# Running sums of three edge stages: stored in full by SyncE, in place of 14 captures a stage by GpSimd

## The chip, the cores and the metric

One core of one Trainium2 chip runs the whole program. The metric is the device time of one execution in microseconds (us). Engines are called by their names in the profile: PE (TensorE), DVE (VectorE), ACT (ScalarE), POOL (GpSimd), SP (SyncE). SP computes nothing here: it issues plain DMA transfers. POOL issues the indirect ones (a row of a table in DRAM for each of 128 partitions, by an index). A transfer that "lands" has raised its semaphore.

## The reference

Two graph blocks on 50,000 nodes and 50,000 edges, with edges sorted by destination node `dst`. First three layers of

```
agg = segment_sum(h[src], dst)            # sum over the edges that end in a node
h   = relu(layernorm((agg + h) / (deg + 1) @ W + b))   # the third layer has no norm
```

then a residual (`x + h`) with a layer norm, and then two attention convolutions, whose sums over a node's edges are of the same kind. All is float32; a row has 128 features.

## The kernel before

Edges are laid out so that partition p holds EC = 392 edges in sequence. A unit is J = 7 edges of each partition (7 x 128 rows of 512 B, 448 KB), and there are NU = 56 units. Every stage runs over the units in order. The stages that matter are `sage_phase` for layer 1 (890 to 1515 us of the profile; its rows have 132 numbers, and it also makes the edge features), `sage_phase` for layer 2 (1530 to 2112 us) and `resid_phase` (2128 to 2752 us). Each is followed by a short fix stage (`layer_fix_phase`, `resid_fix_phase`), and there is a barrier between stages.

In a unit u of such a stage:

- POOL gathers 7 x 128 rows of the nodes at the edges' sources into slot u % 8 of the ring `R` (`indirect_dma_start`, L830 or L1267, seven instructions).
- DVE waits for them, and makes running sums within each node's run of edges, row by row (L913 or L1330, seven instructions that each need the one before), takes the last of each run (L917, L919, or L1333, L1335), and raises the semaphore `xe`. Norms follow (L943 to L951, or L1337 to L1346).
- ACT and PE transpose, multiply by weights, and copy out. SP loads `L`, `V` and others ahead and stores the outputs.

A node whose edges cross from one partition to the next has a sum that is broken at the border. The fix stage mends those: for each partition it needs the running sum at the last edge of its first node (`head`), adds the carried part from the partitions before (`carry` times `tail`), and redoes the row. Which unit holds that edge differs by partition. So, since the ring is overwritten, POOL makes a *capture* every CHUNK = 4 units: one indirect transfer (L815, L1252) that could write each partition's four units of `R` to the table `cap`, and does write them only for the partitions whose edge lies in this chunk (the index `cap_i` sends the others out of bounds). There are 14 captures in a stage. The order on POOL is written out by hand:

```
for u in range(NU):
    if u >= RING:
        if u % CHUNK == 0:
            pool.wait_ge(*captured(u // CHUNK - 2))
        pool.wait_ge(s["xe"], u - RING + 2)
    if u >= RING - 1 and u % CHUNK == CHUNK - 1:
        capture(u // CHUNK - 1)
    ... seven gathers
capture(NU // CHUNK - 1)
```

A capture of chunk k waits until DVE has raised `xe` for the first unit behind the chunk, since that unit's first sum reads the chunk's last row.

SP runs through a list per unit, also written out: in layer 2 `load(k+3)`, `load_x(k-3)`, `store(k-5)`, `store_with_x(k-6)`; in the residual `load(k+3)`, `store_x1(k)`, `store_h(k-2)`, `store_products(k-4)`; each waits on a semaphore of its own.

Of the kernel before, what the change touches and what calls it, by code (L numbers as in the profile page):

```python
# [14 lines left out]
P = 128  # L15
# [5 lines left out]
W0COLS = 132  # L21
# [5 lines left out]
RING = 8  # L27
CHUNK = RING // 2
# [736 lines left out]
def sage_phase(nc, st, layer, table, self_e, out_t):  # L765
# [8 lines left out]
              "ea", "ey", "eo", "o2", "tx"]  # L774
             + [f"{n}{k}" for n in ("ld", "st", "sx", "lv") for k in range(4)] + [f"{n}{k}" for n in ("ms", "es") for k in range(EB)])
    s = fresh_semaphores(nc, st, names)
# [4 lines left out]
    landed = lambda u: (rows_in[u % RING].sem, came[u % RING] + 16 * J * (u // RING + 1))  # L781
    held = [c.n for c in st.caught]
    captured = lambda k: (st.caught[k % 2].sem, held[k % 2] + 16 * (k // 2 + 1))
    index = st.src_i if embed else st.gl_i

    with ExitStack() as ctx:
# [21 lines left out]
        @block.gpsimd  # L808
        def _(pool):
            def capture(k):  # L810
                cap = st.cap0 if embed else st.cap
                pool.wait_ge(s["xe"], min(CHUNK * k + CHUNK + 1, NU))
                pool.sem_inc(s["fence"], 1)
                chunk = R[:, CHUNK * (k % 2):CHUNK * (k % 2 + 1), :, :]
                nc.gpsimd.indirect_dma_start(cap[:, :], bass.IndirectOffsetOnAxis(st.cap_i[:, k:k + 1], 0),  # L815
                                             chunk.rearrange("p u j d -> p (u j d)"), None, bounds_check=P - 1,
                                             oob_is_err=False).then_inc(st.caught[k % 2].sem, 16)
                st.caught[k % 2].n += 16

            for u in range(NU):  # L820
                if u >= RING:
                    if u % CHUNK == 0:
                        pool.wait_ge(*captured(u // CHUNK - 2))
                    pool.wait_ge(s["xe"], u - RING + 2)
                if u >= RING - 1 and u % CHUNK == CHUNK - 1:
                    capture(u // CHUNK - 1)
                pool.sem_inc(s["fence"], 1)
                for j in range(J):
                    t = u * J + j
                    nc.gpsimd.indirect_dma_start(R[:, u % RING, j, :], None, table[:, :],  # L830
                                                 bass.IndirectOffsetOnAxis(index[:, t:t + 1], 0)
                                                 ).then_inc(rows_in[u % RING].sem, 16)
                    rows_in[u % RING].n += 16
            capture(NU // CHUNK - 1)
            for k in (NU // CHUNK - 2, NU // CHUNK - 1):
                pool.wait_ge(*captured(k))

        @block.sync
        def _(sp):
# [33 lines left out]
            for k in range(NU + 6):  # L873
                if k + AHEAD < NU:
                    load(k + AHEAD)
                if embed and 1 <= k <= NU:
                    load_message(k - 1)
                if not embed and 3 <= k < NU + 3:
                    load_x(k - 3)
                if 5 <= k < NU + 5:  # L880
                    store(k - 5)
                if embed and 5 <= k < NU + 5:
                    store_e(k - 5)
                if not embed and k >= 6:
                    store_with_x(k - 6)
            for slot in range(OB):
# [238 lines left out]
def layer_fix_phase(nc, st, layer, self_e, out_t):  # L1125
# [3 lines left out]
    with ExitStack() as ctx:  # L1129
        sb = lambda n, sh, d=F32: ctx.enter_context(nc.sbuf_tensor(f"{n}_{st.phase}", sh, d))  # L1130
        head = sb("head", [P, W0COLS])
        own_row = sb("own_row", [P, P])
# [8 lines left out]
        def _(pool):  # L1141
            cap = st.cap0 if aux_in else st.cap
            width = W0COLS if aux_in else P
# [73 lines left out]
def resid_phase(nc, st):  # L1217
# [4 lines left out]
             + [f"ld{k}" for k in range(LB)] + [f"sa{k}" for k in range(AB)] + [f"sc{k}" for k in range(CB)]  # L1222
             + [f"so{k}" for k in range(OB)])
    s = fresh_semaphores(nc, st, names)
# [3 lines left out]
    landed = lambda u: (rows_in[u % RING].sem, came[u % RING] + 16 * J * (u // RING + 1))  # L1228
    held = [c.n for c in st.caught]
    captured = lambda k: (st.caught[k % 2].sem, held[k % 2] + 16 * (k // 2 + 1))  # L1230

    with ExitStack() as ctx:
# [13 lines left out]
        @block.gpsimd  # L1246
        def _(pool):
            def capture(k):
                pool.wait_ge(s["xe"], min(CHUNK * k + CHUNK + 1, NU))
                pool.sem_inc(s["fence"], 1)  # L1250
                chunk = R[:, CHUNK * (k % 2):CHUNK * (k % 2 + 1), :, :]
                nc.gpsimd.indirect_dma_start(st.cap[:, :], bass.IndirectOffsetOnAxis(st.cap_i[:, k:k + 1], 0),  # L1252
                                             chunk.rearrange("p u j d -> p (u j d)"), None, bounds_check=P - 1,
                                             oob_is_err=False).then_inc(st.caught[k % 2].sem, 16)
                st.caught[k % 2].n += 16

            for u in range(NU):
                if u >= RING:
                    if u % CHUNK == 0:
                        pool.wait_ge(*captured(u // CHUNK - 2))  # L1260
                    pool.wait_ge(s["xe"], u - RING + 2)
                if u >= RING - 1 and u % CHUNK == CHUNK - 1:
                    capture(u // CHUNK - 1)
# [7 lines left out]
            capture(NU // CHUNK - 1)  # L1271
            for k in (NU // CHUNK - 2, NU // CHUNK - 1):
                pool.wait_ge(*captured(k))

        @block.sync
        def _(sp):
# [5 lines left out]
            def store_x1(u):  # L1282
                sp.wait_ge(s["xe"], u + 1)
                sp.dma_start(edge_unit(st.x1e, u), A[:, u % AB, :]).then_inc(sa[u % AB], 16)

            def store_h(u):
# [11 lines left out]
            for k in range(NU + 4):  # L1298
                if k + AHEAD < NU:
                    load(k + AHEAD)  # L1300
                if k < NU:
                    store_x1(k)
                if 2 <= k < NU + 2:
                    store_h(k - 2)
                if k >= 4:
                    store_products(k - 4)
            for k in range(AB):
                sp.wait_ge(sa[k], 16 * (NU // AB))
# [132 lines left out]
def resid_fix_phase(nc, st):  # L1441
    s = fresh_semaphores(nc, st, ["c", "fence", "step", "sd", "ve", "x1", "h", "tp", "ht", "y", "o"])
    with ExitStack() as ctx:
# [8 lines left out]
        def _(pool):  # L1452
            for to, table, width, index in ((head, st.cap, P, st.head_i), (own_row, st.t2x, P, st.fix_self)):
                frm = table.rearrange("p (t d) -> (p t) d", d=P) if table is st.cap else table
                nc.gpsimd.indirect_dma_start(to[:, :], None, frm[:, :], bass.IndirectOffsetOnAxis(index[:, 0:1], 0)
                                             ).then_inc(got.sem, 16)
                got.n += 16
# [664 lines left out]
def build(nc, a, out):  # L2122
# [15 lines left out]
    st.t1, st.t2, st.hx, st.c1 = (dram(n, [NR, P]) for n in ("t1", "t2", "hx", "c1"))  # L2138
    st.xe, st.t2x, st.x1e, st.vj = (dram(n, [NR, P]) for n in ("xe", "t2x", "x1e", "vj"))
    st.q1e, st.sk1e, st.q2e = (dram(n, [NR, P]) for n in ("q1e", "sk1e", "q2e"))  # L2140
# [5 lines left out]
    with ExitStack() as ctx:  # L2146
# [28 lines left out]
        semaphore = lambda n: ctx.enter_context(nc.semaphore(n))  # L2175
        st.pool = [semaphore(f"phase_sem{i}") for i in range(48)]
        st.rows_in = [Landings(semaphore(f"rows_in{i}")) for i in range(RING)]
# [55 lines left out]
```

## Time and profile before

| | us |
|---|---|
| median of three runs (lowest, highest) | 4859.37 (4853.61, 4865.46) |
| the profiled execution, its own time | 4870.35 |
| span of the profiled execution, first to last instruction | 4868.6 |
| DVE busy in it | 3641.1 (75%) |
| PE busy | 3188.5 (65%) |
| POOL busy | 2935.4 (60%) |
| ACT busy | 1760.9 (36%) |

The profiled execution took 11 us more than the median of the runs, and about 2 us lie around its span. Three of the seventeen stages are changed inside, some 1,820 us of the span together. Each row of the profile gives an engine, the line of the kernel, the operation with the tiles it writes and reads, a count, the busy time, and behind a bar how long the engine stood idle just before, and what ended that.

### The profile page before, as it was taken

Reading aid. Unit: us, or ns where it says so; the run is one execution under the profiler, and the core shown is the slowest. Engines: PE = TensorE matmul, PEld = TensorE weight load, DVE = VectorE, ACT = ScalarE, POOL = GpSimd, SP = SyncE. Lnnn points to the kernel's source line nnn. Section 1 sums busy time; section 2 is a strip of 40 time slices with the busy share of each in tenths; the row PEclk is TensorE's granted clock in tenths of the full one; section 3 lists DMA queues with packets and bytes.
Section 4 is the critical chain, followed back from the end, with each engine's and each line's share of the span. In section 5 each row is a group of like instructions: output and inputs, shape, how many; then the busy total and the mean of one; then the engine's idle time right before and its main releaser. Section 6 shows DMA issues by size and latency. Waiting matters only on the chain. (4 is left out here: it accounts for less than half of the span.)

```text
span 4868.6 us, 50687 instructions
## 1 busy us (share of the span) xinstructions
PE 3188.5 (65%) x13590; PEld 2125.1 (44%) x13590; DVE 3641.1 (75%) x7455; ACT 1760.9 (36%) x4721; POOL 2935.4 (60%) x2865
## 2 busy tenths in 40 slices
PE   1817778488883666637778688882886888365552
PEld 0205556366663444424444344442663444254441
DVE  5968889699993888857777366668994676777773
ACT  0006777588883555534444311111440111011110
POOL 0017777576663777757777477770006777267776
PEclk9958999799997555557777677786886787665555
DMA  3117787577774777757777466663995766265552
GB/s 119 39 47 225 254 259 256 171 251 247 249 238 136 229 234 234 227 169 270 260 270 268 169 201 201 204 192 140 378 339 171 210 202 196 75 232 182 182 183 76
DMA packets 542130, 995.91 MB, mean 205 GB/s; under 512 B 148367, under 2 KB 302807, under 8 KB 540782
## 3 DMA queue, kind: packets, MB, share of 16 engines
q1 hardware_dynamic: 442870, 805.40, 49.9%
q0 software_dynamic: 98976, 187.28, 13.4%
q8 instruction: 110, 1.80, 0.2%
q14 instruction: 174, 1.43, 0.1%
HBM read 544.99 MB, written 585.83 MB: 232 GB/s over the span
## 5 line engine op out<-in xcount | busy, mean ns | idle before, releaser
L1685 PE MATMUL psB<-w,hsT 128*128 128x256 f32 x1568 | 566.8, 488 | 0.0
L1745 POOL DMA_INDIRECT out<-C,node_i x392 | 424.9, 1084 | 228.4 <-issue 117.0
L1620 DVE TENSOR_TENSOR KV<-psB,E 128x512 f32<-128x512 f32 x448 | 277.1, 620 | 326.4 <-PE psB L1685 326.2
L1267 POOL DMA_INDIRECT R<-t,gl_i x392 | 437.6, 1116 | 122.9 <-issue 117.0
L830 POOL DMA_INDIRECT R<-t,gl_i x392 | 409.9, 1046 | 122.8 <-issue 116.8
L582 POOL DMA_INDIRECT R<-in_x,xidx_i x392 | 390.1, 995 | 147.9 <-issue 119.3
L830 POOL DMA_INDIRECT R<-t,src_i x392 | 387.0, 987 | 149.1 <-issue 114.9
L1554 POOL DMA_INDIRECT H<-hx,gl_i x392 | 387.0, 987 | 119.6 <-issue 119.3
L1554 POOL DMA_INDIRECT H<-c,gl_i x392 | 385.1, 982 | 119.5 <-issue 119.2
L1660 ACT ACTIVATE hsT<-psA 128x512 f32<-128x512 f32 x224 | 115.0, 543 | 920.3 <-PE psA L1671 918.3
L1070 PE MATMUL psA<-ident,X 128*128 128x128 f32 x784 | 164.9, 373 | 399.9 <-DVE X L951 287.3
L1685 PEld LDWEIGHTS psB<-w,hsT 128*128 128x128 f32 x1568 | 321.0, 230 | 147.9 <-issue 81.8
L913 DVE SCALAR_TENSOR_TENSOR R<-R,cont 128x128 f32<-128x128 f32 x782 | 276.1, 353 | 130.1 <-DMA R<-t,gl_i 95.2
L1878 ACT ACTIVATE hT<-psA 128x512 f32<-128x512 f32 x224 | 115.1, 543 | 596.5 <-PE psA L1907 594.3
L1920 PE MATMUL psB<-w,hT 128*128 128x128 f32 x1568 | 326.6, 368 | 0.0
L1083 PE MATMUL psB<-w,hT 128*128 128x128 f32 x1568 | 314.4, 357 | 0.0
L1429 PE MATMUL psB<-w,hT 128*128 128x256 f32 x784 | 313.6, 531 | 0.0
L1070 PEld LDWEIGHTS psA<-ident,X 128*128 128x128 f32 x784 | 123.5, 189 | 429.8 <-DVE X L951 302.2
L1920 PEld LDWEIGHTS psB<-w,hT 128*128 128x128 f32 x1568 | 272.7, 260 | 63.9 <-issue 53.0
L1671 PE MATMUL psA<-ident,H 128*128 128x128 f32 x784 | 147.0, 345 | 224.3 <-DMA H<-c,gl_i 113.4
L1083 PEld LDWEIGHTS psB<-w,hT 128*128 128x128 f32 x1568 | 262.4, 251 | 63.3 <-issue 63.0
L1824 DVE SCALAR_TENSOR_TENSOR R<-R,cont 128x128 f32<-128x128 f32 x782 | 275.0, 352 | 17.9
(392 smaller groups left out, 7661.2 us busy)
## 6 DMA issues: line engine op xcount, KB each, us to landing
t<-O SPq DMA_DIRECT2D x112, 448.0 KB
edge_emb<-E SPq DMA_DIRECT2D x112, 448.0 KB
E<-edge_emb SPq DMA_DIRECT2D x112, 448.0 KB, 5.1
vj<-KV SPq DMA_DIRECT2D x112, 448.0 KB
V<-vj SPq DMA_DIRECT2D x112, 448.0 KB, 6.3
t<-O SPq DMA_DIRECT2D x56, 462.0 KB, 2.8
xe<-R SPq DMA_DIRECT2D x56, 448.0 KB
t0e<-O SPq DMA_DIRECT2D x56, 448.0 KB, 3.5
```

Of the source, the lines that this page charges most:

```text
L582: nc.gpsimd.indirect_dma_start(R[:, u % ring, j, :], None, x[:, :], bass.IndirectOffsetOnAxis(st.xidx_i[:, t:t + 1], 0)).then_inc(rows_in[ ...
L830: nc.gpsimd.indirect_dma_start(R[:, u % RING, j, :], None, table[:, :], bass.IndirectOffsetOnAxis(index[:, t:t + 1], 0)).then_inc(rows_in[ ...
L913: own.mark(nc.vector.scalar_tensor_tensor(row, before, st.cont[:, t:t + 1], row, ALU.mult, ALU.add))
L1070: ins = nc.tensor.transpose(psA[:, 2 * (u % slots) + h, j * P:(j + 1) * P], X[:, u % NB, (lo + j) * P:(lo + j + 1) * P], st.ident[:, :])
L1083: ins = nc.tensor.matmul(bank[:, j * P:(j + 1) * P], hT[:, u % 2, (lo + j) * P:(lo + j + 1) * P], st.w[layer][:, :], start=False, stop=(j ...
L1267: nc.gpsimd.indirect_dma_start(R[:, u % RING, j, :], None, st.t2[:, :], bass.IndirectOffsetOnAxis(st.gl_i[:, t:t + 1], 0)).then_inc(rows_i ...
L1429: ins = nc.tensor.matmul(bank[:, j * 2 * P:(j + 1) * 2 * P], hT[:, u % 2, (lo + j) * P:(lo + j + 1) * P], st.w4[:, 0, 2 * P:4 * P], start= ...
L1554: nc.gpsimd.indirect_dma_start(H[:, v % KB, j, :], None, table[:, :], bass.IndirectOffsetOnAxis(st.gl_i[:, t:t + 1], 0)).then_inc(rows_in[ ...
L1620: nc.vector.tensor_tensor(KV[:, v % VB, lo:lo + n, :, :], psB[:, b, 0:n * 2 * P].rearrange("p (j c d) -> p j c d", c=2, d=P), E[:, v % QB, ...
L1685: ins = nc.tensor.matmul(bank[:, j * 2 * P:(j + 1) * 2 * P], hsT[:, v % 2, (lo + j) * P:(lo + j + 1) * P], st.w4[:, conv, 0:2 * P], start= ...
L1745: nc.gpsimd.indirect_dma_start(out[:, :], bass.IndirectOffsetOnAxis(st.node_i[:, t:t + 1], 0), C[:, u % OB, j * P:(j + 1) * P], None, boun ...
L1920: ins = nc.tensor.matmul(bank[:, j * P:(j + 1) * P], hT[:, u % 2, (lo + j) * P:(lo + j + 1) * P], weights, start=False, stop=(j == n - 1))
```

## The change

The captures go from the three stages, with the waits for them. In their place SP stores all of a unit's running sums, 448 KB, from the ring to a new table `sums` in DRAM, once `xe` says that the unit is done; a ring slot may be gathered into again when its store has landed (`kept`) and `xe` has come as before. The three fix stages gather `head` from `sums`, by the index `fix_self` that they use already for their own row. The two weighted stages of the attention keep their captures.

```diff
         @block.gpsimd
         def _(pool):
-            def capture(k):
-                cap = st.cap0 if embed else st.cap
-                pool.wait_ge(s["xe"], min(CHUNK * k + CHUNK + 1, NU))
-                pool.sem_inc(s["fence"], 1)
-                chunk = R[:, CHUNK * (k % 2):CHUNK * (k % 2 + 1), :, :]
-                nc.gpsimd.indirect_dma_start(cap[:, :], bass.IndirectOffsetOnAxis(st.cap_i[:, k:k + 1], 0),
-                                             chunk.rearrange("p u j d -> p (u j d)"), None, bounds_check=P - 1,
-                                             oob_is_err=False).then_inc(st.caught[k % 2].sem, 16)
...
             for u in range(NU):
                 if u >= RING:
-                    if u % CHUNK == 0:
-                        pool.wait_ge(*captured(u // CHUNK - 2))
+                    pool.wait_ge(kept[u % RING], 16 * (u // RING))
                     pool.wait_ge(s["xe"], u - RING + 2)
-                if u >= RING - 1 and u % CHUNK == CHUNK - 1:
-                    capture(u // CHUNK - 1)
...
-            capture(NU // CHUNK - 1)
-            for k in (NU // CHUNK - 2, NU // CHUNK - 1):
-                pool.wait_ge(*captured(k))
...
+            def keep_sums(u):
+                sp.wait_ge(s["xe"], u + 1)
+                sp.dma_start(edge_unit(st.sums, u).rearrange("p (j d) -> p j d", d=P), R[:, u % RING, :, 0:P]
+                             ).then_inc(kept[u % RING], 16)
...
                 if not embed and 3 <= k < NU + 3:
                     load_x(k - 3)
+                if 1 <= k <= NU:
+                    keep_sums(k - 1)
                 if 5 <= k < NU + 5:
                     store(k - 5)
```

In `resid_phase` the same, with `keep_sums(k)` right behind `store_x1(k)`. In the fix stages:

```diff
-            nc.gpsimd.indirect_dma_start(head[:, 0:width], None, cap[:, :].rearrange("p (t d) -> (p t) d", d=width),
-                                         bass.IndirectOffsetOnAxis(st.head_i[:, 0:1], 0)).then_inc(got.sem, 16)
+            nc.gpsimd.indirect_dma_start(head[:, :], None, st.sums[:, :],
+                                         bass.IndirectOffsetOnAxis(st.fix_self[:, 0:1], 0)).then_inc(got.sem, 16)
```

POOL at the end of layer 2, as a difference (`-` before, `+` after; `R` is the ring, `cap` the capture table; ISA and branch rows are the change of stage):

```order
-L830 DMA R<-t,gl_i 128x128 x28
-L815 DMA cap<-R,cap_i 128x3584
-L830 DMA R<-t,gl_i 128x128 x7
-L815 DMA cap<-R,cap_i 128x3584
-L786 UNCONDITIONAL_BRANCH
+L807 UNCONDITIONAL_BRANCH
+L816 DMA R<-t,gl_i 128x128 x392
+L785 UNCONDITIONAL_BRANCH
 L66 ISA
```

The stage's 392 gathers now stand in one row with nothing between them; the pair of rows x28 and capture stood there twelve times before, behind a first x49.

SP in the middle of layer 2 before, one unit and the start of the next (`t` is the layer's input and output table, `t2x` its scaled output):

```order
L859 DMA t<-O 128x896
L863 DMA t2x<-O_5 128x896
L843 DMA L<-t 128x896
L855 DMA V<-xe 128x896
L859 DMA t<-O 128x896
```

and after:

```order
L847 DMA t<-O 128x896
L851 DMA t2x<-O_5 128x896
L826 DMA L<-t 128x896
L838 DMA V<-xe 128x896
L842 DMA sums<-R 128x896
```

A fifth transfer stands behind the two loads and ahead of the stores. In layer 1 it is written as `128x7x128`, seven pieces of 512 B a partition, because a row of that ring has 132 numbers; in layer 2 and the residual it is one piece of 3,584 B.

SP in the middle of the residual after the change (five transfers a unit before, without the `sums` row):

```order
L1254 DMA L<-t2x 128x896
L1258 DMA x1e<-A 128x896
L1262 DMA sums<-R 128x896
L1267 DMA hx<-C 128x896
L1272 DMA q1e<-O 128x896
L1272 DMA sk1e<-O 128x896
```

The new store stands right behind the one that waits for the same `xe`.

## Rows read from the trace of the kernel before

**Rows 1.** Busy time by stretch: layer 1, layer 2, residual, weighted stage's middle.

```profile
890.00:1510.00 620.00, 465.05 (x2464) 364.97 (x2464) 536.94 (x1064) 512.40 (x839) 401.15 (x406) 0.88 0.72 229
1540.00:2110.00 570.00, 335.32 (x1288) 250.17 (x1288) 455.59 (x784) 283.87 (x728) 418.76 (x400) 0.56 0.71 223
2140.00:2750.00 610.00, 454.72 (x1400) 256.83 (x1400) 455.10 (x728) 277.82 (x1176) 448.94 (x398) 0.72 0.73 250
3400.00:3600.00 200.00, 160.28 (x927) 121.76 (x927) 197.07 (x608) 83.86 (x162) 9.93 (x10) 0.89 1.00 378
```

**Rows 2.** POOL by line: captures in layer 1; layer 2; residual; score stage's gathers.

```profile
L815 POOL DMA_INDIRECT cap<-R,cap_i x14 | 14.2, 1011 | 60.8 <-issue 40.4 <-DVE X L919 20.3
L830 POOL DMA_INDIRECT R<-t,gl_i x386 | 404.2, 1047 | 117.7 <-issue 115.3 <-DVE X L919 1.8 <-DMA cap<-R,cap_i 0.6
L815 POOL DMA_INDIRECT cap<-R,cap_i x14 | 15.0, 1073 | 11.4 <-DVE X L919 7.5 <-issue 4.0
L1267 POOL DMA_INDIRECT R<-t,gl_i x384 | 429.9, 1120 | 117.0 <-issue 114.9 <-DVE A L1335 1.8 <-DMA cap<-R,cap_i 0.3
L1252 POOL DMA_INDIRECT cap<-R,cap_i x14 | 19.1, 1366 | 12.2 <-DVE A L1335 8.3 <-issue 4.0
L1554 POOL DMA_INDIRECT H<-hx,gl_i x392 | 387.0, 987 | 119.6 <-issue 119.3
```

**Rows 3.** Who waited: DVE for gathers, in layer 1, layer 2, residual.

```profile
DVE gl_i L901 <- DMA R<-t,src_i: 28.0, 3, 23.9
DVE R L913 <- DMA R<-t,gl_i: 95.2, 41, 17.7
DVE R L1330 <- DMA R<-t,gl_i: 120.2, 47, 16.5
```

**Rows 4.** POOL's first and last gather of layer 2, then of the residual (timeline).

```profile
1532.03 0.97 POOL L830 DMA_INDIRECT R<-t,gl_i  x1 [3.59 <-POOLq L67]
...
2078.15 0.95 POOL L830 DMA_INDIRECT R<-t,gl_i  x1 [0.30 <-issue]
...
2129.82 0.99 POOL L1267 DMA_INDIRECT R<-t,gl_i  x1 [3.70 <-POOLq L67]
...
2707.56 1.06 POOL L1267 DMA_INDIRECT R<-t,gl_i  x1 [0.30 <-issue]
```

**Rows 5.** DVE's starts of two units in layer 2 (timeline).

```profile
1704.35 2.74 DVE L913 SCALAR_TENSOR_TENSOR R<-R,cont 128x128 f32<-128x128 f32 x7 [1.45 <-DMA R<-t,gl_i]
...
1713.20 2.71 DVE L913 SCALAR_TENSOR_TENSOR R<-R,cont 128x128 f32<-128x128 f32 x7 [0.24 <-DMA R<-t,gl_i]
```

**Rows 6.** Residual: a long capture on POOL, and DVE at that time (timelines).

```profile
2405.95 1.89 POOL L1252 DMA_INDIRECT cap<-R,cap_i  x1 [0.30 <-issue]
...
2405.86 1.09 DVE L1341 SCALAR_TENSOR_TENSOR C<-total,A 128x896 f32<-128x896 f32 x1
```

**Rows 7.** Durations of layer 2's gathers in ns: least, median, most.

```profile
L830 POOL DMA_INDIRECT R<-t,gl_i x386: 940/944/1865, 1539.5 to 2078.2; - x193
```

**Rows 8.** Who SP waited for in layer 2.

```profile
SPq L863 <- DVE O L936: 396.7, 52, 13.6
```

**Rows 9.** Plain stores, KB each, median us from issue to landing (the page's DMA view).

```profile
hx<-C SPq DMA_DIRECT2D x56, 448.0 KB, 2.8
t0e<-O SPq DMA_DIRECT2D x56, 448.0 KB, 3.5
```

**Rows 10.** DMA queues as packets, MB, share: layer 2; residual (q1 SP's, q0 POOL's).

```profile
q1 hardware_dynamic: 31559, 100.56, 53.4%
...
q1 hardware_dynamic: 39543, 126.03, 57.7%
q0 software_dynamic: 14336, 26.07, 15.5%
```

**Rows 11.** Two captures in a row in the middle of layer 1 (timeline of POOL).

```profile
1152.71 1.01 POOL L815 DMA_INDIRECT cap<-R,cap_i  x1 [3.86 <-issue]
...
1193.76 1.01 POOL L815 DMA_INDIRECT cap<-R,cap_i  x1 [3.86 <-issue]
```

More of the change, by code:

```diff
@@ L781, in sage_phase @@
     landed = lambda u: (rows_in[u % RING].sem, came[u % RING] + 16 * J * (u // RING + 1))
-    held = [c.n for c in st.caught]
-    captured = lambda k: (st.caught[k % 2].sem, held[k % 2] + 16 * (k // 2 + 1))
+    kept = [s[f"rs{k}"] for k in range(RING)]
     index = st.src_i if embed else st.gl_i
@@ L885, in _ @@
                     store_with_x(k - 6)
+            for slot in range(RING):
+                sp.wait_ge(kept[slot], 16 * (NU // RING))
             for slot in range(OB):
@@ L1222, in resid_phase @@
              + [f"ld{k}" for k in range(LB)] + [f"sa{k}" for k in range(AB)] + [f"sc{k}" for k in range(CB)]
-             + [f"so{k}" for k in range(OB)])
+             + [f"so{k}" for k in range(OB)] + [f"rs{k}" for k in range(RING)])
     s = fresh_semaphores(nc, st, names)
@@ L1228, in resid_phase @@
     landed = lambda u: (rows_in[u % RING].sem, came[u % RING] + 16 * J * (u // RING + 1))
-    held = [c.n for c in st.caught]
-    captured = lambda k: (st.caught[k % 2].sem, held[k % 2] + 16 * (k // 2 + 1))
+    kept = [s[f"rs{k}"] for k in range(RING)]
     with ExitStack() as ctx:
@@ L1247, in _ @@
         def _(pool):
[L1248 to L1255, printed above, removed]
             for u in range(NU):
                 if u >= RING:
-                    if u % CHUNK == 0:
-                        pool.wait_ge(*captured(u // CHUNK - 2))
+                    pool.wait_ge(kept[u % RING], 16 * (u // RING))
                     pool.wait_ge(s["xe"], u - RING + 2)
-                if u >= RING - 1 and u % CHUNK == CHUNK - 1:
-                    capture(u // CHUNK - 1)
                 pool.sem_inc(s["fence"], 1)
@@ L1270, in _ @@
                     rows_in[u % RING].n += 16
-            capture(NU // CHUNK - 1)
-            for k in (NU // CHUNK - 2, NU // CHUNK - 1):
-                pool.wait_ge(*captured(k))
         @block.sync
@@ L1284, in store_x1, with keep_sums @@
                 sp.dma_start(edge_unit(st.x1e, u), A[:, u % AB, :]).then_inc(sa[u % AB], 16)
+            def keep_sums(u):
+                sp.wait_ge(s["xe"], u + 1)
+                sp.dma_start(edge_unit(st.sums, u), R[:, u % RING, :, :].rearrange("p j d -> p (j d)")
+                             ).then_inc(kept[u % RING], 16)
             def store_h(u):
@@ L1306, in _ @@
                     store_products(k - 4)
+            for slot in range(RING):
+                sp.wait_ge(kept[slot], 16 * (NU // RING))
             for k in range(AB):
@@ L1452, in _ @@
         def _(pool):
[L1453 to L1455 removed]
+            for to, table, width, index in ((head, st.sums, P, st.fix_self), (own_row, st.t2x, P, st.fix_self)):
+                nc.gpsimd.indirect_dma_start(to[:, :], None, table[:, :], bass.IndirectOffsetOnAxis(index[:, 0:1], 0)
                                              ).then_inc(got.sem, 16)
@@ L2138, in build @@
     st.t1, st.t2, st.hx, st.c1 = (dram(n, [NR, P]) for n in ("t1", "t2", "hx", "c1"))
-    st.xe, st.t2x, st.x1e, st.vj = (dram(n, [NR, P]) for n in ("xe", "t2x", "x1e", "vj"))
+    st.xe, st.t2x, st.x1e, st.vj, st.sums = (dram(n, [NR, P]) for n in ("xe", "t2x", "x1e", "vj", "sums"))
     st.q1e, st.sk1e, st.q2e = (dram(n, [NR, P]) for n in ("q1e", "sk1e", "q2e"))
@@ L2175, in build @@
         semaphore = lambda n: ctx.enter_context(nc.semaphore(n))
-        st.pool = [semaphore(f"phase_sem{i}") for i in range(48)]
+        st.pool = [semaphore(f"phase_sem{i}") for i in range(56)]
         st.rows_in = [Landings(semaphore(f"rows_in{i}")) for i in range(RING)]
```

8 lines of the change are left out of this document (3 added, 5 removed).

## The prediction

> **What bounds the kernel now.** The change touches three stages, so I read the table by stretch first [rows 1]. Its columns are the stretch, its length, the busy time of PE, PE's weight loads, DVE, ACT and POOL, then PE's granted clock, the DMA engines' busy share and GB/s. No engine fills any stretch, so the share of busy time does not say who sets the pace. The views of who waited and of POOL's lines do.
>
> Layer 1: DVE is busy 537 of 620 us [rows 1] and waits only 28.0 us for gathers, 23.9 of it once, for the first unit [rows 3]. POOL meanwhile stands idle 60.8 us ahead of its 14 captures [rows 2]: it reaches each capture and has to wait for DVE. So DVE sets the pace and POOL has time to spare.
>
> Layer 2: DVE waits for gathers 95.2 us, in 41 of 56 units [rows 3]. POOL's 386 gathers in the stretch are busy 404.2 us, and 115.3 of the 117.7 idle us ahead of them are "issue" [rows 2], that is 0.30 us between one and the next. It waits for nobody. From the first gather's start to the last one's end are 2078.15 + 0.95 - 1532.03 = 547.1 us [rows 4], 9.77 a unit. DVE's own work for a unit is shorter: two unit starts stand 8.85 us apart with 0.24 of waiting between [rows 5], so 8.6. POOL sets the pace, and DVE follows with 1.2 us of slack a unit.
>
> Residual: the same picture. DVE waits 120.2 us in 47 units [rows 3], POOL's idle time is issue again [rows 2], and its gathers take 2707.56 + 1.06 - 2129.82 = 578.8 us [rows 4], 10.34 a unit.
>
> **The captures removed.** 13 of 14 stand ahead of a stage's last gather. The fourteenth waits 7.5 us (8.3 in the residual) for DVE behind it [rows 2], while DVE, ACT and SP are still at the last units: it holds nobody. In layer 2 the captures are busy 15.0 us, less one plain capture of 1.0, and their issue time is 4.0 [rows 2]: 18.0 us. In the residual 19.1 - 1.0 + 4.0 = 22.1 us [rows 2]. A plain capture takes 1.01 [rows 2] and some take 1.89 [rows 6]; gathers stretch the same way, from a median of 0.944 to 1.865 [rows 7]. The long capture shown lies over a wide DVE operation, L1341 [rows 6]. If the stretch belongs to the moment and not to the instruction, a gather that stands there will take it over, and then only 13 x (1.01 + 0.30) = 17.0 us are sure. I take 18 for layer 2 and, between 17.0 and 22.1, 19 for the residual. In layer 1 the captures (14.2 us busy) lie in POOL's spare time: 0. Sum of this part: -37 us.
>
> POOL writes its descriptors by software, and the page SBUF — State Buffer of the Trainium skill ("Who interferes with whom") says that a DMA issued by POOL is held up while DVE holds the port pair they share, that SP's never is, but also that two-input tensor operations of DVE should not hold up descriptor writing. The row shown is a scalar_tensor_tensor with two inputs beside a long capture, so here the trace seems not to bear out the last part. By the page's rule a capture would have been 1.01 always and the saving 17.0 a stage, which is my sure part.
>
> **The waits.** A gather into a slot now waits for `kept` of the unit eight before, and for `xe` of the unit seven before, as it did. SP issues that store at the end of the DVE iteration at the latest, since it stands at L863 for 396.7 us of the stage, waiting for DVE's last product [rows 8]. It lands 2.8 us later in one piece, 3.5 us in pieces of 512 B [rows 9]. POOL needs it six units, some 58 us, later. Price 0; if every store were to land only after 60 us, POOL would run at SP's pace. Behind that wait on POOL are only the next gathers. On SP the new store's wait for `xe` is one that the load just ahead of it, or the store of `x1e`, has already passed. It adds one issue to a list that stands still most of the time. Behind it stand the output stores, whose buffers are three or four units deep. Price 0. At the end of a stage SP waits for `kept` too, but the last sums are stored well ahead of its last output. POOL runs further ahead in layer 1, where nobody waits for it: 0. The fix stages gather from another table by the same kind of instruction: 0.
>
> **The DMA traffic added.** 56 x 448 KB a stage, 25.7 MB, 77 MB in all. What it costs in time of the 16 DMA engines: in layer 2 SP's queue took 53.4% of 570 us for four such transfers a unit, 5.44 us or 1.36 each; in the residual 57.7% of 610 us for five, 6.29 us or 1.26 each [rows 10]. I take 1.26 for one more. The residual then needs 6.29 + 1.26 and for the gathers 15.5% of 610 us over 56 units, 1.69 [rows 10]: 9.2 us of a unit that will last (578.8 - 19)/56 = 10.0. Layer 2 needs 0.71 x 570/56 + 1.26 = 8.5 [rows 1] of (547.1 - 18)/56 = 9.45. Both fit, the residual with 8% to spare. Layer 1 needs 0.72 x 620/56 = 8.0 [rows 1] and a store in pieces of 512 B. No row prices that in engine time: at 1.26 it is 9.2, at double that 10.5, of a unit of 10.25 (captures stand four units, 1193.76 - 1152.71 = 41 us, apart [rows 11]). The 512 B stores land in 3.5 us against 2.8 [rows 9], nearer to the first end, so it fits: 0, with 0.25 x 56 = 14 us as the other end. In bytes, the residual needs 7 x 458,752 B in 10.0 us, 321 GB/s; between 3400 and 3600 us this core moves 378 GB/s with its DMA engines 100% busy [rows 1].
>
> The page HBM Reference of the Trainium skill ("Specifications") gives about 358 GB/s as a core's effective share of HBM, more when alone. 321 is under it too, but the rows' 378 shows that the share is no limit here; by 358 the seven transfers take 9.0 us, and the sum stays.
>
> Transfers will still land later when the engines are fuller. In the run of a stage that costs nothing, because DVE has slack to catch up. At its end the last gather's landing is waited for in full. I add 1.5 us for each of the two POOL-bound stages: +3.
>
> **Sum.** -37 + 3 = -34 us. On the profiled execution's span that is 4868.6 to 4835. It took 11 us more than the median of the runs, 4859.4, from which -34 gives **4825 us**.
>
> **Rivals.** (a) *Gathers take over the gain.* The mean gather is 0.987 us in the score stage, 1.047 in layer 2, 1.120 in the residual [rows 2], for the same 128 rows. Should it grow by 0.045 in both stages, 784 x 0.045 = 35 us are lost: 4860, the same. For it: the fuller stage has the longer gathers. Against it: layer 1's share is 0.72, the residual's 0.73 [rows 1], so fullness hardly differs among them, and the stretch seems to be DVE's doing, whose work does not change. (b) *Gathers get shorter.* If the new rhythm falls well between DVE's wide operations and layer 2 goes to 0.987 (-24) and the residual to 1.05 (-27), less what DVE's 8.6 a unit cuts off, about 35 more are gained: 4790. (c) *DMA becomes the bound, slower than before.* The mixed traffic of gathers and stores has gone at 250 GB/s on the mean of the residual [rows 1], and the 378 have almost no gathers in them. If the mixture cannot pass 290 GB/s, a residual unit takes 3.21 MB/290 = 11.1 us in place of 10.34: +41, with layer 2 (2.75 MB in 9.5 us) still -18 and +3 at the ends: 4885. It decides at 311 GB/s, where the residual's unit is as long as before. (d) *Layer 1 alone becomes DMA-bound* by the pieces of 512 B: +14, 4839.
>
> **How the numbers follow.** A measurement of this kernel can tell about 0.2%, 10 us, from no change. Forecast (4808 to 4843) 0.62; (a) 0.10; (b) 0.11; (c) 0.09; (d) 0.08. Faster: 0.62 + 0.11 + 0.08 = 0.81. Same: 0.10. Slower: 0.09. The range goes from 4798, which takes in the near half of (b), to 4856, which takes in (d) and a part of (a): 0.8 and a little more.
>
> **What would show it.** In the changed kernel's profile: gathers of layer 2 from first start to last end in 529 us and of the residual in 560, with 0.30 between them all and no idle time on `kept`; DVE's waits for gathers shorter by about the same 18 and 19 us; mean gather 1.03 to 1.06 and 1.10 to 1.14; the three stretches at 0.80 to 0.93 of DMA share, with the rate in the residual over 300 GB/s in its middle; layer 1's unit still 10.25 us; captures gone from all three. The prediction is wrong if the gathers' mean grows, if POOL waits for `kept` or `xe` in layer 2 or the residual, if DVE waits for gathers in layer 1's middle, or if the DMA share stands at 1.

## The result, and the profile after

| | us |
|---|---|
| before, median of 4 runs (lowest, highest) | 4859.77 (4853.61, 4865.46) |
| after, median of 4 runs (lowest, highest) | 4820.68 (4812.40, 4822.11) |
| ratio, 95% interval | 0.9916 [0.9899, 0.9933] |
| after, the profiled execution and its span | 4820.89, 4819.2 |

The change makes the kernel 0.84% faster, some 41 us (33 to 49 by the interval); 4825 us had been forecast. The two profiled executions lie 49.4 us apart in their spans (4868.6 and 4819.2), since the one of before was 11 us over its median and the one of after lies on it.

First the stages, from the start of a stage's first gather to that of the next stage's, worked out from POOL's timeline in both traces:

| stage | before | after | first to last gather before | after | mean gather before | after |
|---|---|---|---|---|---|---|
| layer 1 | 641.6 | 639.8 | 559.7 | 517.3 | 0.987 | 0.994 |
| layer 2 | 597.8 | 578.4 | 547.1 | 526.0 | 1.046 | 1.038 |
| residual | 641.9 | 615.6 | 578.8 | 555.1 | 1.116 | 1.112 |

They give -1.8, -19.4 and -26.3, together -47.5 us: the gain lies in the two stages where POOL set the pace. Most of it, 40 us, is captures and their issue gaps; the gathers' own time fell by 3.0 and 1.7 us too. In layer 1 POOL's gathers now run ahead (517.3 for 559.7) and the stage ends as it did.

POOL's timeline at the start and end of the gathers of layer 2 and of the residual, with the fetch of `head` behind each, answers to [rows 4]:

```profile
1530.49 0.98 POOL L816 DMA_INDIRECT R<-t,gl_i  x1 [3.65 <-POOLq L67]
...
2054.72 1.81 POOL L816 DMA_INDIRECT R<-t,gl_i  x1 [0.30 <-issue]
2092.49 0.94 POOL L1134 DMA_INDIRECT head<-sums,fix_self  x1 [35.97 <-SPq L1121]
...
2108.92 0.99 POOL L1244 DMA_INDIRECT R<-t,gl_i  x1 [3.75 <-POOLq L67]
...
2663.08 0.94 POOL L1244 DMA_INDIRECT R<-t,gl_i  x1 [0.30 <-issue]
2706.90 0.94 POOL L1436 DMA_INDIRECT head<-sums,fix_self  x1 [42.87 <-SPq L1425]
```

POOL by line, the same two stages (answers to [rows 2]):

```profile
L816 POOL DMA_INDIRECT R<-t,gl_i x392 | 406.9, 1038 | 122.8 <-issue 119.2 <-POOLq L67 3.7
L1244 POOL DMA_INDIRECT R<-t,gl_i x392 | 435.9, 1112 | 122.9 <-issue 119.2 <-POOLq L67 3.7
```

Between 392 gathers there is nothing but 391 gaps of 0.30: POOL waits neither for `kept` nor for `xe`. The sums fit to a tenth: 435.9 + 119.2 = 555.1 in the residual. Before it was 437.6 of gathers, 18.1 of captures ([rows 2], less the last) and 123.1 of gaps. So 18.1 and 3.9 us went with the captures and 1.7 us with the gathers' mean.

DVE's waits for gathers in the two stages (us, times, longest), and the table by stretch with the columns of [rows 1]:

```profile
DVE R L905 <- DMA R<-t,gl_i: 76.8, 46, 17.8
...
DVE R L1312 <- DMA R<-t,gl_i: 96.7, 40, 16.7
```

```profile
890.00:1510.00 620.00, 436.93 (x2464) 336.26 (x2464) 536.61 (x1064) 515.02 (x839) 389.45 (x392) 0.94 0.87 270
1540.00:2085.00 545.00, 332.87 (x1288) 248.94 (x1288) 454.95 (x782) 281.94 (x723) 399.48 (x385) 0.57 0.85 276
2120.00:2700.00 580.00, 436.81 (x1398) 246.57 (x1398) 454.19 (x726) 276.96 (x1175) 427.37 (x383) 0.75 0.86 305
```

DVE waits 18.4 and 23.5 us less than in [rows 3], for the same 455 us of work. The DMA engines' share rose from 0.71 to 0.73 to 0.85 to 0.87, the rate by 41 to 55 GB/s.

### The profile page after: what moved, and what is told of

It reads as the page before. It is cut to its first block and busy times, and to the rows that moved or that the text cites. A ratio compares the mean times of both kernels' runs of the same rounds, so it can differ in the third digit from the quotient of the medians.

```text
span 4819.2 us, 50735 instructions
## 1 busy us (share of the span) xinstructions
PE 3143.5 (65%) x13590; PEld 2088.0 (43%) x13590; DVE 3642.7 (76%) x7455; ACT 1762.5 (37%) x4721; POOL 2883.0 (60%) x2823
## 5 line engine op out<-in xcount | busy, mean ns | idle before, releaser
L1726 POOL DMA_INDIRECT out<-C,node_i x392 | 423.3, 1080 | 226.3 <-issue 117.9
L1601 DVE TENSOR_TENSOR KV<-psB,E 128x512 f32<-128x512 f32 x448 | 277.7, 621 | 323.8 <-PE psB L1666 323.3
L1244 POOL DMA_INDIRECT R<-t,gl_i x392 | 435.9, 1112 | 122.9 <-issue 119.2
L816 POOL DMA_INDIRECT R<-t,gl_i x392 | 406.9, 1038 | 122.8 <-issue 119.2
L582 POOL DMA_INDIRECT R<-in_x,xidx_i x392 | 391.6, 999 | 147.9 <-issue 119.3
L1062 PE MATMUL psA<-ident,X 128*128 128x128 f32 x784 | 154.0, 354 | 408.0 <-DVE X L943 269.6
```

What stands on the lines that cost most here:

```text
L582: nc.gpsimd.indirect_dma_start(R[:, u % ring, j, :], None, x[:, :], bass.IndirectOffsetOnAxis(st.xidx_i[:, t:t + 1], 0)).then_inc(rows_in[ ...
L1601: nc.vector.tensor_tensor(KV[:, v % VB, lo:lo + n, :, :], psB[:, b, 0:n * 2 * P].rearrange("p (j c d) -> p j c d", c=2, d=P), E[:, v % QB, ...
L1726: nc.gpsimd.indirect_dma_start(out[:, :], bass.IndirectOffsetOnAxis(st.node_i[:, t:t + 1], 0), C[:, u % OB, j * P:(j + 1) * P], None, boun ...
```

## The experiments

Each ratio is against the kernel before in the same job, with its 95% interval; "us against after" is worked out from ratios, times 4860.

| run | time | ratio | against after |
|---|---|---|---|
| no captures, no stores | 4838.31 | 0.9908 [0.9893, 0.9923] | -4 |
| captures and stores | 4884.18 | 1.0005 [0.9994, 1.0017] | +43 |
| stores twice | 4845.97 | 0.9923 [0.9912, 0.9935] | +3 |
| captures twice, no stores | 4927.00 | 1.0078 [1.0062, 1.0093] | +79 |
| layer 1 as before | 4818.42 | 0.9924 [0.9907, 0.9941] | +4 |
| wide two-input operations halved | 4740.99 | 0.9762 [0.9750, 0.9775] | -75 |
| reductions halved | 4786.42 | 0.9855 [0.9832, 0.9879] | -30 |
| small operation before | 4783.63 | 0.9845 [0.9826, 0.9863] | -35 |
| small operation behind | 4820.53 | 0.9922 [0.9904, 0.9940] | +3 |
| stores in the last weighted stage too | 4798.02 | 0.9877 [0.9862, 0.9891] | -19 |
| that and halves | 4716.96 | 0.9711 [0.9695, 0.9727] | -100 |
| that, and halves in the last stage | 4713.93 | 0.9708 [0.9688, 0.9727] | -101 |

The first four runs shared a job in which the kernel before took 4882 us, 4852 to 4858 in the others; so ratios compare across jobs, times do not.

### The two halves of the change

```diff
 # no captures, no stores: of the changed kernel
-                sp.dma_start(edge_unit(st.sums, u)..., R[:, u % RING, ...]).then_inc(kept[u % RING], 16)
-                    pool.wait_ge(kept[u % RING], 16 * (u // RING))
 # captures and stores: of the kernel before
+                sp.dma_start(edge_unit(st.sums, u)..., R[:, u % RING, ...]).then_inc(kept[u % RING], 16)
+                    pool.wait_ge(kept[u % RING], 16 * (u // RING))
```

> Captures and the waits for them are left out of the three stages, and nothing stores the sums: the mended rows of the fix stages are left without their head. Theory A (the gain is POOL's capture time and nothing else, the stores are hidden): the same time as the changed kernel, 37 to 50 us under the kernel before; layer 2 from first gather to last about 526 us, the residual 555. Theory B (the stores cost something that the changed kernel pays): 10 us or more faster than the changed kernel, most of it in the residual, and shorter landings of its gathers. Theory C (the gain was not the captures' time but the order they forced on POOL) cannot be told from A by this run.

> The kernel before with the stores and the waits for them added, captures kept. Theory A: 0 to +5 us against the kernel before; gathers of layer 2 547 us and of the residual 579 as before, with a DMA share near 0.85. Theory B: +10 us or more, and the residual's gathers from first to last 590 or more.

The kernel without both still fetches `head` from the old table, which nothing fills any more; the work around it is the same. Without captures and without stores 0.9908, some 45 us; with both 1.0005, some 2 us. The two halves make 45 - 2 = 43, against the 41 of the change. The captures' removal is the gain, and 77 MB of added stores cost 2 to 4 us, not told apart from none. The spans point the same way: with no captures and no stores 531.9 (layer 2) and 555.8 us (residual), with both 544.6 and 573.4, where before has 547.1 and 578.8. A few us of a span prove nothing here: the profiled execution with both lies 30 us under the median of its runs, and even a stage that no kernel changes (L582) took 525 us for its gathers in the first of these executions, and 511 in that of the changed kernel.

### More of each

```diff
 # stores twice: the second to another table, the waits on kept for both
+                for table in (st.sums2, st.sums): sp.dma_start(edge_unit(table, u), R[...]).then_inc(kept[u % RING], 16)
 # captures twice in layer 2 and the residual: of the kernel before
+                for to in (st.cap, st.cap2): nc.gpsimd.indirect_dma_start(to[:, :], ...cap_i...)
```

> The changed kernel with every store of sums made twice, to two tables: 8 transfers of 448 KB a unit in the residual, 7 in layer 2, 7.5 in layer 1. By the account of engine time in the prediction (1.26 us a transfer) the residual would need 10.4 us a unit where POOL needs 9.9, layer 2 9.8 of 9.4, layer 1 10.5 or more of 10.25: +28, +20 and up to +15, in all 40 to 60 us over the changed kernel, DMA share near 1. If instead a transfer costs no more than in the weighted stage (458,752 B x 8 at 378 GB/s, 9.7 us), POOL stays the bound: 0 to +10 us, share 0.95.

> The kernel before with every capture of layer 2 and the residual made twice, the second to another table. Theory A: each costs POOL 1.3 to 1.7 us on the path: +17 to +22 in each stage, +35 to +44 in all. Theory C (the captures cost by their waits and order, not by their own time): 0 to +10.

The stores twice, by the table of stretches:

```profile
890.00:1510.00 620.00, 442.15 (x2464) 346.99 (x2464) 536.50 (x1064) 512.68 (x837) 387.93 (x392) 0.92 0.96 311
1540.00:2075.00 535.00, 321.53 (x1257) 240.72 (x1257) 452.79 (x780) 274.88 (x702) 393.69 (x387) 0.58 0.93 324
2120.00:2680.00 560.00, 415.13 (x1317) 234.43 (x1318) 450.29 (x718) 266.02 (x1155) 428.44 (x382) 0.75 0.96 353
```

At 353 GB/s and a share of 0.96 the mixed traffic still keeps up with POOL: gather spans of 518.3 and 558.3 us, and the kernel 3 us over the changed one, within the intervals. So the account by DMA engine time, by which the second store would not have fitted, is wrong, and the one by bytes (378 GB/s in [rows 1]) holds: the changed kernel's 305 GB/s are well short of a bound. And gathers do not grow with the engines' fullness: mean 1.018 and 1.120 at 0.93 and 0.96, against 1.038 and 1.112 at 0.85 and 0.86. Only in layer 1 does POOL wait for stores, 10.3 us in seven waits, and that stage is no longer for it (640.1 us against 639.8).

The captures twice cost 38 us more than once. POOL in the residual of that run, by line, and two captures on its timeline:

```profile
L1269 POOL DMA_INDIRECT R<-t,gl_i x392 | 432.1, 1102 | 122.9 <-issue 117.7 <-POOLq L67 3.7 <-DVE A L1337 1.5
L1254 POOL DMA_INDIRECT cap<-R,cap_i x14 | 19.7, 1408 | 13.7 <-issue 13.7
L1254 POOL DMA_INDIRECT cap_b<-R,cap_i x13 | 14.1, 1084 | 4.0 <-issue 4.0
```

```profile
2407.62 1.89 POOL L1254 DMA_INDIRECT cap<-R,cap_i  x1 [0.30 <-issue]
2409.82 1.04 POOL L1254 DMA_INDIRECT cap_b<-R,cap_i  x1 [0.30 <-issue]
```

The second captures wait for nothing of their own. Thirteen of them stand ahead of a stage's last gather: 14.8 + 3.9 = 18.7 us in layer 2 and 14.1 + 3.9 = 18.0 in the residual. Layer 2's span grew by 19.7, the residual's by 13.3, where the gathers' mean fell from 1.116 to 1.102 (5.5 us) at the same time. So a capture costs its own time on POOL, and the waits around it cost little. The long duration belongs to a place: the first of the pair takes 1.89, the second, of the same kind and right behind, 1.04.

### Layer 1

```diff
-                if 1 <= k <= NU: keep_sums(k - 1)
+                if not embed and 1 <= k <= NU: keep_sums(k - 1)     # and captures when embed
```

> The changed kernel with layer 1 as it was: captures there, no stores. Theory A: the captures lie in POOL's spare time and the stores of 512 B pieces are hidden, so no difference from the changed kernel, 0 to 3 us. If the stores of layer 1 cost something there (rival d of the prediction), this is up to 14 us faster; if its captures did, slower.

With layer 1 as before 0.9924 [0.9907, 0.9941] against 0.9916: nothing lost and nothing gained. Its captures lay in POOL's spare time, and its stores in pieces of 512 B hold nobody.

### What makes gathers long

In every run the residual's mean gather is over its median, which is 0.944 to 0.948 us. On the timelines of the changed kernel the long gathers stand beside DVE's wide operations, first POOL, then DVE:

```profile
2405.53 0.94 POOL L1244 DMA_INDIRECT R<-t,gl_i  x1 [0.30 <-issue]
2406.78 0.94 POOL L1244 DMA_INDIRECT R<-t,gl_i  x1 [0.30 <-issue]
2408.02 1.70 POOL L1244 DMA_INDIRECT R<-t,gl_i  x1 [0.30 <-issue]
2410.03 1.05 POOL L1244 DMA_INDIRECT R<-t,gl_i  x1 [0.30 <-issue]
```

```profile
2404.44 1.09 DVE L1315 TENSOR_TENSOR A<-R,last_inv 128x896 f32<-128x896 f32 x1
2405.57 1.09 DVE L1317 TENSOR_TENSOR A<-A,L 128x896 f32<-128x896 f32 x1
2406.69 1.09 DVE L1319 TENSOR_REDUCE total<-A 128x7 f32<-128x896 f32 x1
2407.81 1.09 DVE L1323 SCALAR_TENSOR_TENSOR C<-total,A 128x896 f32<-128x896 f32 x1
2408.94 0.20 DVE L1338 RECIPROCAL rs<-sd 128x7 f32<-128x7 f32 x1
2409.17 1.09 DVE L1328 SCALAR_TENSOR_TENSOR C<-C,rs 128x896 f32<-128x896 f32 x1
```

The gather at 2406.78 begins inside the reduction, which has one large input, and takes 0.94. The one at 2408.02 begins inside L1323, which ends at 2408.90, and ends at 2409.72, 0.82 later. The one at 2410.03 begins inside L1328 (ends 2410.26) and ends at 2411.08, again 0.82 later. In the whole stage 49 gathers begin 0.08 to 0.21 us behind the start of L1323, and all end 0.81 to 0.83 behind its end (mean duration 1.81); five begin 0.03 to 0.04 ahead of it and take 0.94. From this a theory of holding was made: a gather that begins inside a wide DVE operation with two inputs is held until that operation's end, and ends some 0.82 us behind it. The residual's gathers take 435.9 us together; at 0.944 each they would take 370.0, so holding costs 65.8 us of the stage.

The traces can say more on what kind of operation holds. The stage of L1601 has a DVE operation of the same kind, `TENSOR_TENSOR`, whose first input `psB` lies in PSUM and not in SBUF. A gather begins inside it and is not held (POOL, then DVE, changed kernel):

```profile
2902.67 0.94 POOL L1535 DMA_INDIRECT H<-hx,gl_i  x1 [0.30 <-issue]
```

```profile
2902.50 0.68 DVE L1601 TENSOR_TENSOR KV<-psB,E 128x512 f32<-128x512 f32 x1
```

Counted over the fourteen traces, for gathers that begin 0.05 us or more behind the start of a DVE operation of at least 0.55 us and 0.15 us or more ahead of its end: of 4945 inside operations with two inputs in SBUF every one ends 0.81 to 0.87 us behind that operation; 1328 inside the one with an input in PSUM and 2518 inside reductions take 0.94 to 0.98 us, as if alone. So what holds is two inputs in SBUF; size is no way out, since operations of these 128x512 with both inputs in SBUF, which the next run has, do hold.

Two runs tried it by width:

```diff
 # halved: each wide two-input operation of layer 2 and the residual in two, rows 0 to 3 and 4 to 6
-                nc.vector.tensor_tensor(a, a, wide(L[:, u % LB, :]), ALU.add).then_inc(s["xe"], 1)
+                for lo, n in HALVES:
+                    ins = nc.vector.tensor_tensor(a[:, lo:lo + n, :], a[:, lo:lo + n, :], wide(L[:, u % LB, :])[:, lo:lo + n, :], ALU.add)
+                ins.then_inc(s["xe"], 1)
 # reductions halved: only these
-                own.link(nc.vector.tensor_reduce(total[:, u % 2, :], a, AX.X, ALU.add))
+                for lo, n in HALVES:
+                    own.mark(nc.vector.tensor_reduce(total[:, u % 2, lo:lo + n], a[:, lo:lo + n, :], AX.X, ALU.add))
+                own.wait()
```

> The changed kernel with the wide two-input operations of DVE in layer 2 (L917, L919, L951, L936 of the kernel before) and in the residual (L1333, L1335, L1341, L1346) each made as two, of 4 and 3 rows. Theory D (a gather that begins while such an operation runs is held until that operation ends, and ends about 0.8 us after): longest gather near 1.4 us in place of 1.86, mean of layer 2's down from 1.04 to about 0.99 and of the residual's from 1.11 to about 1.03, POOL's stages shorter by 15 to 20 and 25 to 32 us, less what DVE's extra starts cost: 30 to 50 us under the changed kernel. Theory E (gathers stretch because the DMA engines are full): means and longest as they were, time within 5 us.

> The changed kernel with only DVE's wide reduction (one input; 1.08 us) of layer 2 and the residual made as two, of 4 and 3 rows; the wide operations with two inputs stay whole. Theory D in its narrow form (only an operation with two inputs in SBUF holds a gather): longest gather still 1.86 us, means 1.04 and 1.11 as in the changed kernel, time within 5 us of it. Theory G (any wide DVE operation holds a gather): means down by about a fifth of what the half-width run took off, 0.02 to 0.03 us each, 10 to 20 us faster.

Halving the two-input operations took 75 us from the changed kernel, more than expected. The residual of that run, as POOL's gathers and DVE's waits:

```profile
L1257 POOL DMA_INDIRECT R<-t,gl_i x392: 940/944/1362, 2084.8 to 2584.5; - x196
```

```profile
DVE R L1325 <- DMA R<-t,gl_i: 16.5, 1, 16.5
```

The longest gather is 1.36 in place of 1.86, spans 496.1 and 500.6 us in place of 526.0 and 555.1, and DVE waits for gathers once, at the start: the residual is no longer POOL's to pace. The whole fall of the spans, 29.9 and 54.5 us, is the gathers' own time (376.8 and 381.4 us in place of 406.9 and 435.9); the two stages became 26.6 and 50.8 us shorter. But halving the reductions, which hold nobody, took 30 us too, nearly all in the residual (520.0 for 555.1; layer 2 521.4 for 526.0). Both expectations of that run missed. The trace showed why: the reduction in two takes a little longer, 1.15 for 1.09, and the wide sum (L1327 here) begins later. POOL, then DVE:

```profile
2333.72 0.95 POOL L1246 DMA_INDIRECT R<-t,gl_i  x1 [0.30 <-issue]
```

```profile
2332.50 1.15 DVE L1322 TENSOR_REDUCE total<-A 128x4 f32<-128x512 f32 x2
2333.68 1.16 DVE L1327 SCALAR_TENSOR_TENSOR C<-total,A 128x896 f32<-128x896 f32 x1
```

In 36 units a gather now begins 0.03 to 0.04 us behind its start and is not held; in 14 it begins 0.16 behind and is. So not width alone, but which of the two begins first, or nearly so. That is a cause found after the fact, and two runs were made to try it, with one copy of 128x7 numbers that does nothing useful:

```diff
                 own.link(nc.vector.tensor_reduce(total[:, u % 2, :], a, AX.X, ALU.add))
+                own.mark(nc.vector.tensor_copy(less[:, u % 2, :], total[:, u % 2, :]))      # before
                 nc.vector.scalar_tensor_tensor(wide(C[:, u % CB, :]), per_row(total[:, u % 2, :]), -1.0 / P, a, ...
+                own.mark(nc.vector.tensor_copy(less[:, u % 2, :], total[:, u % 2, :]))      # or behind
```

> The changed kernel, with one more small copy on DVE (less<-total, 128x7, some 0.15 us) in every unit of the residual, between the reduction of L1319 and the wide sum of L1323; it does no useful work. Theory W (a gather that begins while the wide sum runs is held to its end, so what counts is which of the two begins first): the wide sum begins 0.15 us later, the gather that begins 1.24 us after the end of the wide product before it begins first and is not held; mean gather of the residual from 1.11 to about 1.02, the residual 25 to 35 us shorter, the kernel by as much, though DVE has more to do. Rival N (the gain of the halved reductions came from their width or from less traffic on the port): DVE has more to do and no op is narrower, so nothing is gained, residual span 555 as in the changed kernel, the kernel within 5 us of it or slower.

> The same small copy, but behind the wide sum, which then begins where it did. Theory W: no gain, mean gather of the residual 1.11 as in the changed kernel, residual span within 5 us of its 555, the kernel within 5 us of the changed one. Rival N: the same as in the run before, whatever it is, since the same instructions run.

The same instructions, in another order: 0.9845 [0.9826, 0.9863] before, 0.9922 [0.9904, 0.9940] behind, in one job. More work for DVE makes the kernel 35 us faster if it stands ahead of L1323, and does nothing that can be told if it stands behind. The copy ahead, on POOL's and DVE's timelines:

```profile
2401.36 0.95 POOL L1244 DMA_INDIRECT R<-t,gl_i  x1 [0.30 <-issue]
2402.61 0.95 POOL L1244 DMA_INDIRECT R<-t,gl_i  x1 [0.31 <-issue]
```

```profile
2401.40 1.09 DVE L1319 TENSOR_REDUCE total<-A 128x7 f32<-128x896 f32 x1
2402.52 0.17 DVE L1320 COPY less<-total 128x7 f32<-128x7 f32 x1
2402.61 1.13 DVE L1324 SCALAR_TENSOR_TENSOR C<-total,A 128x896 f32<-128x896 f32 x1
```

The wide sum begins 1.21 us behind the reduction's start in place of 1.12, the gather begins with it and not 0.08 behind, and takes 0.95. Now DVE pays a little: the sum takes 1.13 for 1.09 (1.16 in the run before). The residual's gathers by line, with the copy ahead and then behind:

```profile
L1244 POOL DMA_INDIRECT R<-t,gl_i x392 | 402.1, 1026 | 123.0 <-issue 119.2 <-POOLq L67 3.7
L1244 POOL DMA_INDIRECT R<-t,gl_i x392 | 439.2, 1120 | 122.9 <-issue 119.2 <-POOLq L67 3.7
```

With the copy ahead they take 402.1 us for the changed kernel's 435.9, and the span is 521.3 for 555.1: holding costs 32.1 us in place of 65.8. With the copy behind it costs 69.1, and the span is 558.4. The rival, that the gain of the halved reductions came from narrower operations or less traffic, falls.

### Stores in the last weighted stage, and all together

```diff
-            capture(NU // CHUNK - 1)                                             # last weighted stage
...
+                    dve.wait_ge(kept[u % RING], 16 * (u // RING))
...
+                sp.dma_start(edge_unit(st.sums, u), R[:, u % RING, ...]).then_inc(kept[u % RING], 16)
```

> The changed kernel with the same change in the last weighted stage, where POOL scatters the output: captures gone, SP stores the sums, DVE waits for the store before it reuses a slot. Theory A: POOL sets the pace there too, so its 14 captures at 0.98 + 0.30 us are the gain: 15 to 19 us under the changed kernel. Rival F (the 66.5 us that DVE waits for captures in that stage are a cost of their own): 40 to 60 us.

> The edits of the two runs before this one together. If they are independent, the sum of their gains: 45 to 65 us under the changed kernel.

> The run with both edits, and half-width operations in the last weighted stage too (the three wide ones with two inputs). Theory D: its scatters' mean falls from 1.066 to about 1.00 us and the stage from first to last scatter from 538 to 510 to 520 us; 15 to 28 us under the run with both edits.

DVE's waits in the last weighted stage, in the changed kernel, and then with the captures gone there too:

```profile
DVE R L1786 <- DMA cap<-R,cap_i: 66.5, 12, 6.9
...
DVE C L1815 <- DMA out<-C,node_i: 50.9, 21, 3.3
```

```profile
DVE C L1830 <- DMA out<-C,node_i: 96.2, 45, 3.8
```

The stage's scatters (L1726) go from 560.0 to 537.7 us from first to last and the kernel loses some 19 us. Of the 66.5 us that DVE waited for captures 45.3 come back as waits for scatters: a removed wait pays only up to the next one. With the halves as well the kernel stands at 0.9711, 100 us under the changed kernel where 45 to 65 were expected; the two alone measured 19 and 75, and the expectation had priced the halves too low. Halving in the last stage too was to bring 15 to 28 us more and brought none that can be told (0.9708), though its scatters' mean went from 1.066 to 1.048 and their span from 536.9 to 529.8. The intervals of the two runs are some 16 and 19 us wide, so those 7 us could not be told if they reached the end. 4713.93 us, 2.9% under the kernel before, is the best version that was run.

## Why the prediction was right, step by step

**Who sets the pace.** Right: spans of 529 and 560 us were foretold for layer 2 and the residual, and were 526.0 and 555.1. Layer 1 was priced at 0, and its stage moved by -1.8; undoing its part changed nothing that can be told.

**The captures, -18 and -19.** Right in kind, small by 3 us. From the rows of both kernels 14.0 + 4.0 = 18.0 us went with layer 2's captures and 18.1 + 3.9 = 22.0 with the residual's. For the residual I chose 19 between 17.0 and 22.1, in the belief that gathers would take over part of the held time. They did, in the place I had looked at: before, 5 captures and 43 gathers began inside L1341 (L1323 after) and were held; after, 49 gathers were. But that is six more holds of 0.87, 5.2 us, and elsewhere in the stage the gathers longer than 1.3 us fell from 28 to 18. Together the gathers' time fell by 1.7 us, and in layer 2 by 3.0, for which the sum had no term. The take-over was real and another part of the rhythm paid it back, which no row of before could foretell.

**Who holds whom.** The stretch did belong to the moment, and the two-input operation beside the long capture did make it. What was wrong is how I read the page for it. I took the long capture as speaking against the last part of what the page SBUF — State Buffer ("Who interferes with whom") of the Trainium skill says, since writing descriptors should not be held by such operations. The section gives that as an inference, and it has another rule, which I had left out: a DVE instruction with two SBUF inputs contends with a GpSimd instruction that reads SBUF. The same section states that a tensor_reduce never contends on this chip, and that the order of issue decides who blocks. The traces agree with the first, if a gather counts as such an instruction (its 128 indices are in SBUF): 1.81 us inside the operation with two SBUF inputs, 0.94 where one input is in PSUM. They agree with the second (0.94). They agree with the third on POOL's side: every gather that began 0.05 us or more behind the operation's start was held, none that began up to 0.03 behind. With the gather first DVE is hardly blocked, 1.12 to 1.17 us for 1.09. So "1.01 always, and 17.0 a stage" did not follow from the page. It moved the sum little. That it is the index which makes the gather wait was not tried, and stays an inference.

**The waits at nothing.** Right where it counts: in layer 2 and the residual no wait of POOL ends on `kept`, and two stores a unit did not bring one either. In layer 1, where POOL runs ahead and takes each slot as soon as it is free, six waits, 3.4 us together, do end on a store; POOL has that time to spare. The store lands later than I had it, though, for all three stages together:

```profile
sums<-R SPq DMA_DIRECT2D x168, 448.0 KB, 6.4
```

6.4 us and not the 2.8 of [rows 9]. Against the six units, some 58 us, before POOL needs the slot, that is still nothing.

**DMA traffic.** The sign was right and the working too pessimistic. It put the residual's need at 9.2 us of 10.0 by engine time; by that a second store would have cost 40 us or more, and it cost 3. The engines' busy time per transfer is no fixed price: worked out as in the prediction, the residual's 0.96 of 560 us over 56 units, less 1.7 for the gathers, is 7.9 us for seven transfers, 1.13 each in place of the 1.26 that the trace of before gave at a share of 0.73. The rival by which DMA becomes the bound at 311 GB/s falls with 353.

**+3 for later landings.** Not borne out: what lies between the last gather and the next stage's first changed by +1.7 us in layer 2 and -2.6 in the residual, together -0.9. No run tried landings by themselves.

**The sum.** -34 forecast, -41 measured, and -34 lies inside the measurement's own interval. Three terms were mis-sized, all the same way: the residual's captures (19 chosen, 22.0 gone), the gathers' own time (nothing forecast, 4.7 gone) and the ends (+3 forecast, -0.9). The two traces add up to -47.5 us for the three stages, 6 more than the medians; that rest is within what one execution differs from another here. Rivals (a), (b), (c) and (d) all fell: means of 1.038 and 1.112 are 0.01 or less under those of before, and layer 1's stage did not grow.

## What to carry to other kernels

Before you price a removed instruction on a POOL queue, show that the queue is the one that is never idle but for issue; then its own duration plus the 0.30 gap is the saving, and the same instruction in a stage that DVE paces is worth nothing. An engine that writes bulk tables through another queue can replace selective transfers, if the sum of bytes per unit stays under the rate that a trace of the same kernel has shown; busy share is a poor meter for that. And lay gathers beside DVE's wide two-input operations on one timeline: whether they begin just ahead of them or just behind was worth 35 us here, as much as the whole change.

## What the runs showed of the hardware

- A gather of 128 rows occupies POOL for 0.94 us plus 0.30 of issue. Begun inside a wide DVE operation with two inputs in SBUF it takes up to 1.87 and ends 0.81 to 0.87 behind that operation. With one of the two inputs in PSUM, or inside a reduction, it is not held. A gather that began up to 0.03 us behind the operation's start was not held in any trace, one that began 0.05 or more behind always was; between 0.031 and 0.046 both occur. At half width the longest is 1.36 to 1.44.
- The other way round the price is small: a 128x896 operation of DVE during whose first 0.046 us a gather begins and is not held takes 1.12 to 1.17 us for 1.09 (1693 of them in the fourteen traces).
- This couples two engines that exchange no semaphore at that point. In the residual the long gathers come at one place of nearly every unit, 49 of 56, so 0.09 us of DVE time moved 34 us of the stage.
- Mixed traffic of gathers, loads and stores reached 353 GB/s in the residual's stretch at a DMA share of 0.96; with 0.86 it was 305. At 0.96 the gathers' mean was 1.120, at 0.86 it was 1.112.
- The same coupling shows as scatter between executions. The profiled one with the small operation ahead took 4813.0 us, where the median of its runs is 4783.6. In it the gathers of the untouched stage of L582 last 533.5 us from first to last, against 510.9 in the changed kernel's; 41 of them are over 1.3 us, against 18, and over 392 x 0.944 us they take 44.2 us more, against 21.6. Of the fourteen traces four have that stage at 523 to 534 us and ten at 508 to 514. Why this stage falls one way or the other was not followed up.
